# Window attention: paired row-maximum scores, denominators spread by DMA, and the product with the reciprocals on GpSimd

## The chip, the cores and the metric

The program runs on one core of one Trainium2 chip. The metric is the device time of one execution in microseconds (us). The engines are TensorE (PE in the rows, its weight loads PEld), VectorE (DVE), ScalarE (ACT), GpSimd (POOL) and SyncE (SP, which here only issues DMAs). A queue name with a q (SPq, ACTq, POOLq) stands for the engine's own instruction stream that issues DMAs.

## The reference

The input x is 2 images of 96 channels, 256x256. The part that the change touches most is window attention: after a layer norm the image is cut into 19x19 = 361 overlapping windows of 16x16 positions (step 14), and each window of both images goes through a 4-head attention (queries and keys 16 wide per head, values 24):

```
q = (y @ wq); k = (y @ wk); v = (y @ wv)            # 4 heads
scores = einsum('bhnd,bhmd->bhnm', q, k) / sqrt(hd_q)
attn = softmax(scores, axis=-1)
out = einsum('bhnm,bhmd->bhnd', attn, v)
tok = out @ wproj + tok
```

The overlaps are averaged. Then follow an MLP with a GELU and a 5x5 depthwise convolution over 192 hidden channels, and a clustering layer, each with its normalisation.

## The kernel before, in words

The program is a row of stages, one after the other: statistics, norm1, attention (`stage_attend`), expand (`stage_expand`, first MLP product and GELU), convolution (`stage_conv`), contract, a small affine stage, and cluster. Intermediate tensors lie in HBM between stages: `y_normed`, `attended`, `hidden`, `hidden_sum`.

In attention one iteration handles one window of both images (512 positions), 361 in all, software-pipelined: in step t the engines work on windows t+2 (projections), t (scores for the row maximum), t-1 (scores for the softmax) and t-2 (output). Each engine runs its own list of instructions in order and waits on semaphores (`after`), so the order in each `step` function is fixed by hand, four steps per turn of the hardware loop.

The scores must come out nearly as exact as float32 from bf16 products. Queries and keys are therefore split into three bf16 parts (`parts` 0, 1, 2: the rounded value, the rounded rest, and the rest of the rest). ScalarE writes part 0 (`qk_hi`), VectorE the rest (`qk_rest`), ScalarE part 1 (`qk_mid`, L608), GpSimd part 2 (`split`, `qk_lo`, L747). SP then stacks six combinations of parts on the partitions of `qs` and `ks` by 12 DMAs (L468, L471), each 64 source partitions to 16 destination partitions times 4 heads, 1 KB a row.

The scores are computed twice. First query by key (`s_unit`, L487, eight units of two matmuls, 96 stacked rows) into `psS`, whose row maxima VectorE takes (`reduce`, L665, eight per step, two `psS` halves in turn). The negated maxima go through a transpose (L524), a copy to `nmt` and a DMA on ScalarE's queue (L595) into two further rows of `qs`. Then key by query (`t_unit`, L497, 98 rows, maximum already subtracted), and ScalarE takes the exponential (L588) into `pr`. `pv` (L509) multiplies with the values and, in a 25th column of each head, gives the denominators. ScalarE copies the result to `os_` (L605). One matmul with the constant `denom` (L549) spreads each head's denominator over its 32 rows, ScalarE takes logarithm and exponential for the reciprocal (L614, L616), VectorE multiplies (L693), and the output projection follows (L573). GpSimd adds the window into the strip `av` (`gather`).

In `stage_expand` SP loads two tensors per tile and stores `hidden` (L945) with rows of 528 bytes. In `stage_conv` SP per hidden channel loads `hin` (L1115, 4752 contiguous bytes per partition), four pieces of band table (L1117) and stores the sum `z` (L1123).

Of the kernel before, what the change touches and what calls it, by code (L numbers as in the profile page):

```python
# [26 lines left out]
P = 128  # L27
# [30 lines left out]
def constants():  # L58
# [11 lines left out]
    denom = np.zeros((P, P), np.float32)  # L70
    for h in range(HEADS):
        denom[h * VW + DV, h * VW:(h + 1) * VW] = 1.0
    onecols = np.zeros((1, P), np.float32)
    onecols[0, DV::VW] = 1.0
# [5 lines left out]
    return dict(c_pairs=pairs, c_fold=fold, c_batch=batch, c_same=same, c_headc=headc, c_first=first, c_ident=ident, c_groups=groups, c_centre=centre, c_mean=mean, c_denom=denom, c_onecols=onecols)  # L80
# [123 lines left out]
def stage_affine(nc, e, gain, shift, tag):  # L204

    NT = HW // T
    with ExitStack() as ctx:
# [6 lines left out]
        std = sb("std", [C, B])  # L214
        pm = ctx.enter_context(nc.psum_tensor(f"{tag}_pm", [C, 2, T], F32))
        done = ctx.enter_context(nc.semaphore(f"{tag}_done"))
        rooted = ctx.enter_context(nc.semaphore(f"{tag}_rooted"))
        summed = ctx.enter_context(nc.semaphore(f"{tag}_summed"))
        block = ctx.enter_context(nc.Block())

# [18 lines left out]
        @block.tensor  # L239
        def _(pe):  # L240
            pe.wait_ge(done, 2)
            nc.tensor.matmul(pm[:, 0, 0:B], e.groups[:], mv[:, :, 0], start=True, stop=True).then_inc(summed, 1)
            pe.wait_ge(done, 6)
            nc.tensor.matmul(pm[:, 1, 0:B], e.groups[:], spread[:], start=True, stop=True).then_inc(summed, 1)
# [132 lines left out]
def stage_attend(nc, e):  # L377
# [15 lines left out]
    KQ = 6 * DQ  # L393
    KM = KQ + 2
    U = 4
    SC = PS * W
    with ExitStack() as ctx:
# [4 lines left out]
        def sem(name):  # L402
# [8 lines left out]
        w_in = sb("w_in", [C, 2 * QK + C])  # L411
        n1w, n1b = sb("n1w", [C, 1]), sb("n1b", [C, 1])
        denom = sb("denom", [P, P])
# [12 lines left out]
        rcp = sb("rcp", [P, T2])  # L426
        pw = sb("pw", [C, T2])
        psS = ctx.enter_context(nc.psum_tensor("at_psS", [P, 2, T], F32))
# [4 lines left out]
        w_loaded, w_done, w_bias, ready = sem("w_loaded"), sem("w_done"), sem("w_bias"), sem("ready")  # L433
        y_in, staged, a_out = sem("y_in"), sem("staged"), sem("a_out")
# [5 lines left out]
        t_mm, t_exp, pv_mm, o_sb, d_mm, d_ln, d_rcp, o_n, p_mm, p_sb, acc, fin = (  # L440
            sem(n) for n in ("t_mm", "t_exp", "pv_mm", "o_sb", "d_mm", "d_ln", "d_rcp", "o_n", "p_mm", "p_sb", "acc", "fin"))
# [7 lines left out]
        def _(sp):  # L449
            wsrc = ((w_in[:, 0:QK], a["L0_conv_wq"]), (w_in[:, QK:2 * QK], a["L0_conv_wk"]),  # L450
                    (w_in[:, 2 * QK:], a["L0_conv_wv"]), (denom[:], a["c_denom"]),
# [8 lines left out]
            def step(t, m, has):  # L460
                n = (m + 2) % U
# [11 lines left out]
            pipeline(sp, NP, U, 2, 0, step)  # L473

        NST = 6 * 2 * 16

        @block.tensor
        def _(pe):
            pe.wait_ge(w_done, 1)
            nc.tensor.matmul(psM[C:C + 1, 0:2 * QK + C], n1b[:], w_in[:], start=True, stop=True).then_inc(w_bias, 1)  # L480
            pe.wait_ge(w_done, 6)

            def s_unit(t, m, u):
                b, nt, hp = u // 4, u // 2 % 2, u % 2
                after(pe, s_max, 8, t, u - 1)
                for h in (2 * hp, 2 * hp + 1):
                    mm = nc.tensor.matmul(psS[:, u % 2, (h % 2) * TOK:(h % 2 + 1) * TOK],  # L487
                                          qs[0:KQ, m, h, b * TOK + nt * P:b * TOK + nt * P + P],
                                          ks[0:KQ, m, h, b * TOK:(b + 1) * TOK], start=True, stop=True)
                mm.then_inc(s_mm, 1)  # L490
# [11 lines left out]
            def pv(t, m, b):  # L502
                after(pe, t_exp, 4, t, 2 * b + 2)
                if b == 0:
                    after(pe, v_sb, 1, t, 1)
                    after(pe, d_ln, 1, t)
# [8 lines left out]
            def step(t, m, has):  # L515
                n, l, o = (m + 2) % U, (m - 1) % U, (m - 2) % U
                if has(t - 1):

                    if has(t + 1):
                        after(pe, v_sb, 1, t + 1, 1)  # L520
                    if has(t - 3):
                        after(pe, p_sb, 1, t - 3, 1)
# [3 lines left out]
                if has(t):  # L526
                    pe.wait_ge(stacked[m], stack_count(t, m, U) * NST)
                    s_unit(t, m, 0)
                    s_unit(t, m, 1)
# [6 lines left out]
                if has(t):  # L536
                    s_unit(t, m, 2)
                if has(t - 2):
                    pv(t - 2, o, 1)
                if has(t):  # L540
                    s_unit(t, m, 3)
                if has(t):
                    s_unit(t, m, 4)
                if has(t - 1):
                    pe.wait_ge(maxrow[l], stack_count(t - 1, l, U) * 16)
                    t_unit(t - 1, l, 0)
# [3 lines left out]
                if has(t):  # L550
                    s_unit(t, m, 5)
# [7 lines left out]
                if has(t - 1):  # L559
                    t_unit(t - 1, l, 1)  # L560
                if has(t):
                    s_unit(t, m, 6)
# [1280 lines left out]
```

## Time and profile before

| what | value |
|---|---|
| median of 3 runs | 9726.7 us (9717.39 to 9735.26) |
| the profiled execution | 9715.73 us, span 9714.1 us |
| PE busy | 8491.1 us (87%) |
| DVE busy | 6046.7 us (62%) |
| ACT busy | 5531.9 us (57%) |
| POOL busy | 1820.9 us (19%) |
| attention stage | first stacking DMA at 709.3 us, last exponential started at 4453.8 us |
| expand | about 4516 to 5656 us |
| convolution | about 5679 to 6526 us |

Busy times of the page leave out the time in which an engine issues DMAs. SP therefore has no busy time on the page at all: what its queue does is read from the timeline, where each `SPq` row is one issue (or a run of issues of one line) with its own duration, and from the waits of the queue.

### The profile page before, as it was taken

The page shows a single profiled execution, that of the slowest core. Times are in us where ns is not written, and L with a number is a line of the kernel's source. Part 1 is how long each engine was busy: PE and PEld are TensorE (multiplying, and loading weights), DVE is VectorE, ACT ScalarE, POOL GpSimd, SP SyncE. Part 2 cuts the span into 40 slices and gives each one's busy share as a digit, 9 for nine tenths or more (in the row PEclk, how much of TensorE's full clock was granted, in tenths as well). Part 3 has the DMA queues.
Part 4 walks back from the last instruction along what each step waited for, and adds up shares of the span by engine and source line. Part 5 has one row for each costly group of instructions (what it writes and reads, how often), then busy time and mean ns, then how long its engine had stood idle before and what let it go on. Part 6 is the DMA issues. An engine that isn't in the chain of part 4 may idle for free. (4 is left out here: it accounts for less than half of the span.)

```text
span 9714.1 us, 166508 instructions
## 1 busy us (share of the span) xinstructions
PE 8491.1 (87%) x47619; PEld 4250.7 (44%) x47619; DVE 6046.7 (62%) x11587; ACT 5531.9 (57%) x8674; POOL 1820.9 (19%) x2460
## 2 busy tenths in 40 slices
PE   2979999999999999996888879986766999989998
PEld 1325555555555555552322335542222555545554
DVE  6347777777777777774344446653334777757776
ACT  2976777777777777775888842221112444434444
POOL 0002333333333333332000012223332000000000
PEclk9989999999999999998999999997777999989999
DMA  7653333333333333323888889999997011111110
GB/s 270 201 173 94 115 108 101 103 113 110 102 101 113 114 101 102 109 96 99 197 197 192 197 228 306 307 290 274 285 273 208 26 52 52 39 39 52 52 52 26
DMA packets 1072225, 1376.88 MB, mean 142 GB/s; under 512 B 120994, under 2 KB 892258, under 8 KB 1053346
## 3 DMA queue, kind: packets, MB, share of 16 engines
q1 hardware_dynamic: 1029216, 1263.12, 45.2%
q0 software_dynamic: 30672, 110.12, 4.2%
q10 hardware_dynamic: 12274, 2.96, 0.1%
q8 instruction: 21, 0.34, 0.0%
q14 instruction: 42, 0.34, 0.0%
HBM read 655.98 MB, written 432.93 MB: 112 GB/s over the span
## 5 line engine op out<-in xcount | busy, mean ns | idle before, releaser
L665 DVE TENSOR_REDUCE at_mx<-at_psS 128x2 f32<-128x512 f32 x2888 | 1895.7, 688 | 378.7 <-PE at_psS L487 309.1
L588 ACT ACTIVATE at_pr<-at_psT 128x1024 f32<-128x1024 f32 x1444 | 1439.1, 1022 | 516.6 <-PE at_psT L497 516.6
L487 PE MATMUL at_psS<-at_ks,at_qs 96*128 96x256 bf16 x5776 | 997.9, 274 | 5.4 <-DMA at_ks<-at_parts 3.0
L497 PE MATMUL at_psT<-at_qs,at_ks 98*128 98x256 bf16 x5776 | 873.9, 273 | 97.4 <-DMA at_qs<-at_nmt 97.4
L1263 PE MATMUL ct_ps<-ct_zin,ct_w 96*96 96x512 f32 x1024 | 627.1, 781 | 291.2 <-DVE ct_out L1302 252.4
L1146 PE MATMUL cv_ps<-cv_hin,cv_band 128*128 128x390 f32 x2304 | 779.6, 496 | 87.5 <-POOL cv_band L1134 79.6
L487 PEld LDWEIGHTS at_psS<-at_ks,at_qs 96*128 96x128 bf16 x5776 | 506.5, 98 | 626.9 <-DVE at_mx L665 359.3
L509 PE MATMUL at_psO<-at_pr,at_vs 128*32 128x256 f32 x11552 | 773.0, 385 | 2.1 <-ACT at_pr L588 2.1
L1177 DVE TENSOR_TENSOR cv_z<-cv_d,cv_hin 64x1152 f32<-64x1152 f32 x384 | 539.4, 1405 | 315.5 <-ACT cv_d L1162 309.5
L497 PEld LDWEIGHTS at_psT<-at_qs,at_ks 98*128 98x128 bf16 x5776 | 522.4, 97 | 339.4 <-issue 281.5
L1146 PEld LDWEIGHTS cv_ps<-cv_hin,cv_band 128*128 128x128 f32 x2304 | 427.8, 190 | 439.6 <-POOL cv_band L1134 71.2
L747 POOL TENSOR_TENSOR at_parts<-at_rest,at_parts 128x512 f32 (+1 forms) x361 | 416.5, 1154 | 1082.7 <-ACT at_parts L608 1082.5
L1573 ACT ACTIVATE cl_fsq<-cl_ps_p 128x512 f32<-128x512 f32 x512 | 305.8, 597 | 543.2 <-PE cl_ps_p L1450 543.1
L1450 PE MATMUL cl_ps_p<-cl_g,cl_wft 97*128 97x512 f32 x1024 | 553.7, 624 | 44.8 <-ACT cl_g L1567 44.7
L1162 ACT ACTIVATE cv_d<-cv_ps,cv_bias 128x1170 f32<-128x1170 f32 x192 | 237.4, 1237 | 605.8 <-PE cv_ps L1146 493.6
L1276 ACT ACTIVATE ct_res<-ct_xin,ct_shift,ct_gain 96x1024 f32<-96x1024 f32 x128 | 151.7, 1232 | 755.4 <-DMA ct_ain<-attended 755.4
L1450 PE MATMUL cl_ps_p<-cl_g,cl_wvt 97*128 97x512 f32 x1024 | 577.2, 647 | 0.3
L972 PE MATMUL ex_ph<-ex_yt,ex_w1n 96*96 96x512 f32 x1024 | 516.7, 630 | 59.4 <-ACT ex_hid L1007 59.3
L1134 POOL COPY cv_band<-cv_bandr 128x256 f32<-128x256 f32 x192 | 219.3, 1142 | 1800.5 <-DMA cv_bandr<-taps_padded 1796.0
L1302 DVE TENSOR_TENSOR ct_out<-ct_ps,ct_res 96x512 f32<-96x512 f32 x256 | 159.5, 680 | 583.8 <-DMA x<-ct_out 534.2
L1263 PEld LDWEIGHTS ct_ps<-ct_zin,ct_w 96*96 96x96 f32 x1024 | 214.5, 217 | 703.6 <-issue 430.9
L509 PEld LDWEIGHTS at_psO<-at_pr,at_vs 128*32 128x32 f32 x11552 | 301.3, 109 | 485.1 <-ACT at_pr L588 282.7
(205 smaller groups left out, 14842.4 us busy)
## 6 DMA issues: line engine op xcount, KB each, us to landing
at_qs<-at_parts SPq DMA_DIRECT2D x2166, 64.0 KB, 2.5
at_ks<-at_parts SPq DMA_DIRECT2D x2166, 64.0 KB, 2.5
hidden<-ex_hid SPq DMA_DIRECT2D x144, 792.0 KB, 9.6
cv_hin<-hidden SPq DMA_DIRECT2D x192, 594.0 KB, 4.8
hidden_sum<-cv_z SPq DMA_DIRECT2D x192, 576.0 KB, 4.4
ct_zin<-hidden_sum SPq DMA_DIRECT2D x126, 768.0 KB, 15.7
at_ys<-y_normed POOLq DMA_DIRECT2D x152, 384.0 KB, 5.0
stats_xin<-x SPq DMA_DIRECT2D x24, 2048.0 KB, 7.1
```

The lines of the kernel that those rows point to most:

```text
L487: mm = nc.tensor.matmul(psS[:, u % 2, (h % 2) * TOK:(h % 2 + 1) * TOK], qs[0:KQ, m, h, b * TOK + nt * P:b * TOK + nt * P + P], ks[0:KQ, m, ...
L497: mm = nc.tensor.matmul(psT[:, u % 2, h % 2, kt * TOK:(kt + 1) * TOK], ks[0:KM, m, h, b * TOK + kt * P:b * TOK + kt * P + P], qs[0:KM, m, ...
L509: mm = nc.tensor.matmul(psO[h * VW:(h + 1) * VW, b * TOK:(b + 1) * TOK], vs[:, m, b * 2 + kt, h * VW:(h + 1) * VW], pr[:, 2 * b + h // 2, ...
L588: nc.scalar.activation(pr[:, u].rearrange("p h k n -> p h (k n)"), psT[:, u % 2, :, :], ACT.Exp).then_inc(t_exp, 1)
L665: nc.vector.tensor_reduce(mx[:, 2 * hp:2 * hp + 2, b * 2 + nt], psS[:, u % 2, :].rearrange("p (h k) -> p h k", h=2), AX.X, ALU.max).then_i ...
L747: nc.gpsimd.tensor_tensor(part[:, 2, :], rest[:], part[:, 1, :], ALU.subtract).then_inc(qk_lo, 1)
L972: nc.tensor.matmul(ph[:, k % 2, :], w1n[:, k % 2 * C:(k % 2 + 1) * C], yt[:, o, s * T:(s + 1) * T], start=True, stop=True).then_inc(h_mm, 1)
L1146: mm = nc.tensor.matmul(ps[:, m % 2, j, 0:JN * NO].rearrange("p (k b o) -> p (k b) o", k=JN, b=B), band[:, m, sh].rearrange("p s r -> p (s ...
L1177: nc.vector.tensor_tensor(z[rows, m].rearrange("p k b w -> p (k b) w"), d[rows, m % 2].rearrange("p j (q o) -> p (j q) o", o=WB + 1)[:, :, ...
L1263: mm = nc.tensor.matmul(ps[:, s, :], w2[:, k, :], zin[:, m, k, :, s, :], start=(k == 0), stop=(k == G - 1))
L1450: nc.tensor.matmul(ps_p[:, u % 2, :], w[:, f * P:(f + 1) * P], g[:, m, h * T:(h + 1) * T], start=True, stop=True).then_inc(S["p_mm"], 1)
L1573: nc.scalar.activation(fsq[:, m, f, h * T:(h + 1) * T], ps_p[:, u % 2, :], ACT.Square).then_inc(S["f_sq"], 1)
```

## The change: what it does

In attention:

- Row-maximum scores: only three leading part combinations (48 rows) are used. They are stacked for heads 0 and 1 on partitions 0 to 47 and for heads 2 and 3 on partitions 64 to 111; the other three combinations of a head stand in the other half. A unit is now four matmuls of 48 rows, alternating between the two halves, into both halves of `psS`; there are four units and four reductions of 1024 elements per partition, in place of eight of 512. A unit waits for the reduction of the unit before.
- The stacking takes 24 DMAs of 32 source partitions in place of 12 of 64.
- The DMA of the negated maxima moves from ScalarE's queue to the head of SP's step.
- The denominator matmul, its constant and its PSUM pass go. Four DMAs on SP spread one row of `os_` per head over 32 rows of `rb`; ScalarE takes logarithm and exponential there, one step later (t-3), and GpSimd multiplies (`divide`) in place of VectorE.
- Part 1 of the split is written by GpSimd in place of ScalarE.
- Before the loop two blocks of 32 partitions of `qs` and `ks` are set to zero; the tail has one step more.

Outside attention: `hidden` gets the layout (channel, strip, ...), so that a store has rows of 2112 bytes and a load of `hin` nine pieces of 528 bytes per partition; the store of `z` moves from SP to ScalarE's queue; the constant `groups` is loaded in the stage that uses it.

```
 @block.sync (attention)
+                n, l = (m + 2) % U, (m - 1) % U
+                if has(t - 1):
+                    after(sp, nmt_sb, 1, t - 1, 1)
+                    sp.dma_start(qs[KQ:KM, l, :, :], nmt[:, :]).then_inc(maxrow[l], 16)
+                if has(t - 2):
+                    after(sp, o_sb, 1, t - 2, 1)
+                    for h in range(HEADS):
+                        sp.dma_start(rb[h * VW:(h + 1) * VW, :],
+                                     os_[h * VW + DV:h * VW + DV + 1, :].unsqueeze(1).to_broadcast([1, VW, T2])).then_inc(spread, 16)
                 if has(t + 2):
                     after(sp, qk_lo, 1, t + 2, 1)
                     sp.nop().then_inc(e.passed, 1)
                     after(sp, t_mm, 4, t - 1)
-                    for row, part in enumerate((0, 0, 0, 1, 1, 2)):
-                        sp.dma_start(qs[row * DQ:(row + 1) * DQ, n],
-                                     parts[0:QK, n % 2, part, :]).then_inc(stacked[n], 16)
-                    for row, part in enumerate((0, 1, 2, 0, 1, 0)):
-                        sp.dma_start(ks[row * DQ:(row + 1) * DQ, n],
-                                     parts[QK:2 * QK, n % 2, part, :]).then_inc(stacked[n], 16)
+                    for pair in range(2):
+                        two, mine = slice(2 * pair, 2 * pair + 2), slice(pair * QK // 2, (pair + 1) * QK // 2)
+                        its = slice(QK + pair * QK // 2, QK + (pair + 1) * QK // 2)
+                        for row, (pq, pk) in enumerate(LEAD):
+                            at = slice(HALF * pair + row * DQ, HALF * pair + (row + 1) * DQ)
+                            sp.dma_start(qs[at, n, two, :], parts[mine, n % 2, pq, :]).then_inc(stacked[n], 16)
+                            sp.dma_start(ks[at, n, two, :], parts[its, n % 2, pk, :]).then_inc(stacked[n], 16)
+                        for row, (pq, pk) in enumerate(REST):
+                            at = slice(HALF * (1 - pair) + row * DQ, HALF * (1 - pair) + (row + 1) * DQ)
+                            sp.dma_start(qs[at, n, two, :], parts[mine, n % 2, pq, :]).then_inc(stacked[n], 16)
+                            sp.dma_start(ks[at, n, two, :], parts[its, n % 2, pk, :]).then_inc(stacked[n], 16)
...
 s_unit (TensorE)
-                b, nt, hp = u // 4, u // 2 % 2, u % 2
-                after(pe, s_max, 8, t, u - 1)
-                for h in (2 * hp, 2 * hp + 1):
+                b, hh = u // 2, u % 2
+                after(pe, s_max, 4, t, u)
+                for nt in range(2):
+                    for pair in range(2):
+                        rows, h = slice(HALF * pair, HALF * pair + KS3), 2 * pair + hh
...
 TensorE step
-                if has(t - 2):
-                    after(pe, o_sb, 1, t - 2, 1)
-                    nc.tensor.matmul(psO[:], denom[:], os_[:], start=True, stop=True).then_inc(d_mm, 1)
...
 ScalarE step
-                if has(t - 1):
-                    after(act, nmt_sb, 1, t - 1, 1)
-                    nc.scalar.dma_start(qs[KQ:KM, l, :, :], nmt[:, :]).then_inc(maxrow[l], 16)
+                if has(t - 3):
+                    after(act, spread, HEADS * 16, t - 3, HEADS * 16)
+                    nc.scalar.activation(rb[:], rb[:], ACT.Ln).then_inc(d_ln, 1)
+                    after(act, d_ln, 1, t - 3, 1)
+                    nc.scalar.activation(rb[:], rb[:], ACT.Exp, scale=-1.0).then_inc(d_rcp, 1)
...
 GpSimd
+                after(pool, qk_rest, 1, p, 1)
+                after(pool, qk_lo, 1, p)
+                nc.gpsimd.tensor_copy(part[:, 1, :], rest[:]).then_inc(qk_mid, 1)
                 after(pool, qk_mid, 1, p, 1)
                 nc.gpsimd.tensor_tensor(part[:, 2, :], rest[:], part[:, 1, :], ALU.subtract).then_inc(qk_lo, 1)
+            def divide(p):
+                after(pool, d_rcp, 1, p, 1)
+                after(pool, p_mm, 1, p)
+                nc.gpsimd.tensor_tensor(rcp[:], os_[:], rb[:], ALU.mult).then_inc(o_n, 1)
...
 expand, conv
-    e.hid = dram("hidden", (MLP, PH, RS, NS, B * PW))
+    e.hid = dram("hidden", (MLP, NS, PH, RS, B * PW))
-                    sp.dma_start(z3[bass.ds(t - 1, 1)].squeeze(0), z[:, o].rearrange("p k b w -> p k (b w)")).then_inc(stored[o], 16)
+                    nc.scalar.dma_start(z3[bass.ds(t - 1, 1)].squeeze(0), z[:, o].rearrange("p k b w -> p k (b w)")).then_inc(stored[o], 16)
```

The first place at which the order of instructions moves is SP's list in the attention loop. This is one step of it before (`at_parts` the split queries and keys, `at_qk_lo` the semaphore of the last part, `at_t_mm` that of the second scores):

```order
L96 REGISTER_ALU [waits at_qk_lo]
L468 DMA at_qs<-at_parts 16x4x512 [waits at_t_mm]
L468 DMA at_qs<-at_parts 16x4x512 x5
L471 DMA at_ks<-at_parts 16x4x512 x6
L96 REGISTER_ALU
```

The same step now, up to the second stacking DMA (`at_nmt` the transposed maxima, `at_rb` the spread denominators, `at_o_sb` the semaphore of the output copy `os_`):

```order
L470 DMA at_qs<-at_nmt 2x16x128 [waits at_nmt_sb]
L91 REGISTER_ALU
L474 DMA at_rb<-at_os 32x1x512 [waits at_o_sb]
L474 DMA at_rb<-at_os 32x1x512 x3
L91 REGISTER_ALU
L91 REGISTER_ALU [waits at_qk_lo]
L485 DMA at_qs<-at_parts 16x2x512 [waits at_t_mm]
L486 DMA at_ks<-at_parts 16x2x512
```

The list grew from 12 DMAs with one point of waiting to 1 + 4 + 24 with three; the last two rows stand for 24, since their like (lines L485, L486, L489, L490) follow 11 more times in pairs.

The second place is TensorE's list around the middle of a step. Before, the denominator matmul stands between the second scores of the window before and a unit of the first scores (`at_maxrow1` is the semaphore of the maxima's DMA):

```order
L96 ISA [waits at_maxrow1]
L497 MATMUL at_psT<-at_qs,at_ks 128x256 [waits at_t_exp]
L497 MATMUL at_psT<-at_qs,at_ks 128x256 x3
L549 MATMUL at_psO<-at_os,at_denom 128x512 [waits at_o_sb]
L96 REGISTER_ALU
L487 MATMUL at_psS<-at_ks,at_qs 128x256 [waits at_s_max]
L487 MATMUL at_psS<-at_ks,at_qs 128x256
```

Now, at the same place:

```order
L91 REGISTER_ALU [waits at_maxrow3]
L517 MATMUL at_psT<-at_qs,at_ks 128x256 [waits at_t_exp]
L517 MATMUL at_psT<-at_qs,at_ks 128x256 x3
L91 REGISTER_ALU
L507 MATMUL at_psS<-at_ks,at_qs 128x256 [waits at_s_max]
L507 MATMUL at_psS<-at_ks,at_qs 128x256 x3
```

The denominator matmul is gone, and a unit of first scores has four matmuls behind one wait for VectorE in place of two; TensorE still waits here for the maxima's DMA, which SP now issues.

## Rows read from the trace of the kernel before

**Rows 1.** Busy time by stretch: norm1, attention, expand, convolution, contract; clock, DMA share, GB/s last.

```profile
core 0: us, PE busy (x) PEld busy (x) DVE busy (x) ACT busy (x) POOL busy (x), PEclk, DMA share, GB/s
170.00:640.00 470.00, 445.05 (x995) 152.05 (x996) 182.44 (x247) 442.08 (x744) 0.00 (x0) 0.98 0.66 205
...
1740.00:2740.00 1000.00, 954.87 (x7627) 530.90 (x7624) 735.46 (x1351) 707.15 (x965) 348.48 (x591) 1.00 0.34 108
...
4560.00:5100.00 540.00, 462.73 (x988) 159.21 (x987) 217.23 (x244) 480.04 (x680) 0.00 (x0) 0.96 0.83 195
...
5700.00:6100.00 400.00, 371.19 (x1104) 203.99 (x1103) 257.90 (x184) 113.54 (x92) 108.17 (x92) 1.00 1.01 304
...
7000.00:7400.00 400.00, 278.61 (x453) 95.21 (x452) 138.57 (x224) 66.38 (x56) 126.42 (x28) 0.74 1.04 278
```

**Rows 2.** Timeline of attention, SP's and ScalarE's issues and one matmul: start, us, engine.

```profile
2001.04 4.35 SPq L471 DMA_DIRECT2D at_ks<-at_parts  x6
...
2003.07 0.62 ACTq L595 DMA_DIRECT2D at_qs<-at_nmt  x1
...
2006.94 0.61 PE L497 MATMUL at_psT<-at_qs,at_ks 98*128 98x256 bf16 x4 [0.89 <-DMA at_qs<-at_nmt]
...
2008.34 3.73 SPq L468 DMA_DIRECT2D at_qs<-at_parts  x6
...
2012.11 4.32 SPq L471 DMA_DIRECT2D at_ks<-at_parts  x6
...
2014.08 0.62 ACTq L595 DMA_DIRECT2D at_qs<-at_nmt  x1
```

**Rows 3.** Line L468: duration of one issue in ns, minimum, median, maximum; landing.

```profile
L468 SPq DMA_DIRECT2D at_qs<-at_parts x2166: 547/594/1516, 709.3 to 4425.1; - x197
...
DMA to landing us min/median/max: 2.4/2.5/3.4
```

**Rows 4.** What SP's queue waited for in attention: us in total, times, longest.

```profile
SPq L464 <- POOL at_parts L747: 781.5, 356, 4.0
```

**Rows 5.** Issues of other lines, duration in ns: minimum, median, maximum.

```profile
L595 ACTq DMA_DIRECT2D at_qs<-at_nmt x361: 620/621/1272, 729.4 to 4445.5; - x181
...
L945 SPq DMA_DIRECT2D hidden<-ex_hid x144: 591/1169/4000, 4561.3 to 5656.3; - x144
...
L1117 SPq DMA_DIRECT2D cv_bandr<-taps_padded x768: 316/326/1182, 5679.2 to 6511.7; - x192
...
L1123 SPq DMA_DIRECT2D hidden_sum<-cv_z x192: 372/418/2244, 5701.1 to 6526.2; - x192
...
L1080 SPq DMA_DIRECT2D cv_bias<-L_conv_dw_b x1: 444/444/444, 5665.6 to 5665.6; - x1
```

**Rows 6.** Groups of instructions in attention: busy us, mean ns of one.

```profile
L487 PE MATMUL at_psS<-at_ks,at_qs 96*128 96x256 bf16 x5776 | 997.9, 274 | 5.4 <-DMA at_ks<-at_parts 3.0 <-DVE at_mx L665 2.4
...
L549 PE MATMUL at_psO<-at_os,at_denom 128*128 128x512 f32 x722 | 370.0, 593 | 0.7 <-ACT at_os L605 0.7
...
L665 DVE TENSOR_REDUCE at_mx<-at_psS 128x2 f32<-128x512 f32 x2888 | 1895.7, 688 | 378.7 <-PE at_psS L487 309.1
L690 DVE COPY at_vs<-at_psM 128x512 f32<-128x512 f32 x361 | 249.9, 692 | 111.0 <-PE at_psM L556 111.0
L693 DVE TENSOR_TENSOR at_rcp<-at_os,at_rcp 128x512 f32<-128x512 f32 x361 | 248.8, 689 | 13.8 <-ACT at_rcp L616 13.8
...
L747 POOL TENSOR_TENSOR at_parts<-at_rest,at_parts 128x512 f32 (+1 forms) x361 | 416.5, 1154 | 1082.7 <-ACT at_parts L608 1082.5
```

**Rows 7.** The setting of constants before the loop, from the timeline.

```profile
679.87 6.88 DVE L638 MEMSET at_ks<- 2x8192 bf16 x1 [1.66 <-issue]
```

**Rows 8.** What SP's queue waited for in the convolution.

```profile
SPq L1115 <- DVE cv_z L1177: 24.4, 35, 5.9
```

**Rows 9.** DMA issues of the page, convolution: KB each, median us to landing.

```profile
cv_hin<-hidden SPq DMA_DIRECT2D x192, 594.0 KB, 4.8
hidden_sum<-cv_z SPq DMA_DIRECT2D x192, 576.0 KB, 4.4
```

More of the change, by code:

```diff
@@ L505, in pv @@
                     after(pe, v_sb, 1, t, 1)
-                    after(pe, d_ln, 1, t)
+                    after(pe, o_sb, 1, t)
                 for kt in range(2):
@@ L520, in step @@
                         after(pe, v_sb, 1, t + 1, 1)
-                    if has(t - 3):
-                        after(pe, p_sb, 1, t - 3, 1)
+                    if has(t - 4):
+                        after(pe, p_sb, 1, t - 4, 1)
                     after(pe, nm2, 1, t - 1, 1)
@@ L572, in step @@
                         after(pe, nmt_sb, 1, min(t, NP))
+                        if has(t - 4):
+                            after(pe, p_sb, 1, t - 4, 1)
                     nc.tensor.matmul(psM[0:C, :], wp[:], rcp[:], start=True, stop=True).then_inc(p_mm, 1)
@@ L575, in step @@
                     pv(t - 1, l, 0)
-                if has(t - 1):
                     t_unit(t - 1, l, 3)
-            pipeline(pe, NP, U, 2, 2, step)
+            pipeline(pe, NP, U, 2, 3, step)
         @block.scalar
@@ L625, in step @@
                     exp(t - 1, 3)
-            pipeline(act, NP, U, 2, 2, step)
+            pipeline(act, NP, U, 2, 3, step)
         @block.vector
@@ L684, in step @@
                 if has(t):
-                    for u in range(3, 6):
-                        reduce(t, u)
+                    reduce(t, 1)
                 if has(t + 2):
@@ L817, in slot @@
                 p = i * NW + j
+                if not fixed(p) or p >= LAG:
+                    divide(p - LAG)
                 if not fixed(p) or 1 <= p <= NP:
@@ L1119, in step @@
                                              [[PH, RS], [TQ * PH, 2], [1, RS * PH]])).then_inc(loaded[m], 16)
-                if has(t - 1):
-                    o = (m - 1) % U
-                    after(sp, added, 2, t)
-                    sp.dma_start(z3[bass.ds(t - 1, 1)].squeeze(0), z[:, o].rearrange("p k b w -> p k (b w)")).then_inc(stored[o], 16)
-            pipeline(sp, MLP, U, U, 1, step)
-            for m in range(U):
-                sp.wait_ge(stored[m], 16 * (MLP // U))
+            pipeline(sp, MLP, U, U, 0, step)
         @block.gpsimd
@@ L1157, in step @@
             def step(t, m, has):
-                after(act, added, 2, t - 1)
-                after(act, c_mm, 1, t, 1)
-                act.nop().then_inc(e.passed, 1)
-                bias_c = bias[:, t:t + 1] if isinstance(t, int) else bias[:, bass.ds(t, 1)]
-                nc.scalar.activation(d[:, m % 2], ps[:, m % 2, :, 0:JN * NO], ACT.Gelu, bias=bias_c).then_inc(c_act, 1)
-            pipeline(act, MLP, U, 0, 0, step)
+                if has(t):
+                    after(act, added, 2, t - 1)
+                    after(act, c_mm, 1, t, 1)
+                    act.nop().then_inc(e.passed, 1)
+                    bias_c = bias[:, t:t + 1] if isinstance(t, int) else bias[:, bass.ds(t, 1)]
+                    nc.scalar.activation(d[:, m % 2], ps[:, m % 2, :, 0:JN * NO], ACT.Gelu, bias=bias_c).then_inc(c_act, 1)
+                if has(t - 1):
+                    o = (m - 1) % U
+                    after(act, added, 2, t)
+                    nc.scalar.dma_start(z3[bass.ds(t - 1, 1)].squeeze(0), z[:, o].rearrange("p k b w -> p k (b w)")).then_inc(stored[o], 16)
+            pipeline(act, MLP, U, 0, 1, step)
+            for m in range(U):
+                act.wait_ge(stored[m], 16 * (MLP // U))
         @block.vector
```

139 lines of the change are left out of this document (61 added, 78 removed).

## The prediction

> **What bounds the kernel now.** I read the stretches first, to see which stage the change can move. Attention fills some 3,700 us; there TensorE is busy 955 of 1000 us, VectorE 735, ScalarE 707, GpSimd 348, and the DMA engines only a third of the time [rows 1]. The reader is to see two things: TensorE looks like the bound, and the queue that issues DMAs has no column at all. So the second view was the timeline of SP's own queue. Per window it issues six stacking DMAs in 3.73 us, the next six start 3.77 us after the first, and those take 4.32 [rows 2]; that is 8.09 us. The stage's pace follows from the first and last issue of line L468: (4425.1 - 709.3 - 3.1) / 360 = 10.31 us per window [rows 3]. The third view, the waits of SP's queue, closes the account: 781.5 / 356 = 2.20 us per window for the last part of the split [rows 4], and 8.09 + 2.20 = 10.29. SP is thus full to 78% with issues alone, in a stage in which the page gives it no busy time.
>
> Two more things are to be seen in the rows on issues. One issue of this kind takes 594 ns, never under 547 [rows 3], and the first of a run is no cheaper than the rest, so it isn't a full queue that holds them. And while ScalarE issues its own DMA of 0.62 us at 2003.07, SP's run of six takes 4.35 us in place of 3.73 [rows 2]: issues of the two queues exclude each other.
>
> **The change, part by part.**
>
> *SP's list in attention.* It removes 12 issues and adds 24 + 1 + 4. For the 24 stacking DMAs the trace has no row with 32 source rows. Bounds: what an issue costs in the convolution, 0.326 us, where both sides of the transfer have the same rows [rows 5], plus the gap of 3.77 / 6 - 0.594 = 0.034 us: 0.36 us; and from above what one costs in the slower runs now, 4.32 / 6 = 0.72 us. Three kinds of transfer in the trace have sides that are cut differently: the stacking (64 rows to 16 partitions, 594 ns), the maxima (32 rows to 2 partitions, 8 KB, 620 ns) and the stores of hidden (1536 pieces, at least 591 ns) [rows 3, 5]. Their rows, pieces and bytes differ by large factors and their price hardly. The new ones (32 rows to 16 partitions times 2 heads) are cut differently too, so I take the price of now, 0.628 us with its gap: 24 x 0.628 = 15.07 us. The maxima's DMA costs SP 0.62 + 0.03 = 0.65 us, at the head of its step. The four that spread one row to 32 partitions have a nearest row in the bias of the convolution, one HBM row spread to all partitions: 444 ns [rows 5], so 4 x 0.48 = 1.92 us (bounds 4 x 0.36 and 4 x 0.65). With 0.1 us for the added points of waiting the list takes 15.07 + 0.65 + 1.92 + 0.1 = 17.74 us. That is longer than the pace of now, so SP's list becomes the pace: 17.74 - 10.31 = 7.43 us more, times 361 windows = +2,682 us.
>
> The Trainium skill, "DMA: Bandwidth & Descriptors", section "Issuing engines are not separate DMA queues", says that the sequencer's time to initiate a DMA is usually small relative to the DMA itself. By that rule the added issues would cost nothing and only TensorE's savings would remain. The trace doesn't agree here: 0.594 us is a quarter of the 2.5 us to landing, and twelve in a row take 8.09 of 10.31 us.
>
> *Do SP's waits come on top?* I say no. Behind SP's wait for `o_sb` stand the spreads and all stacking of that step; TensorE needs that stack two steps later, ScalarE the spreads one step later. The output product behind `os_` and the projection behind the split stand in TensorE's list ahead of its wait for the maxima, so they run while SP still issues the stack of the step before. From the maxima's issue to the next one it takes 2014.08 - 2003.07 = 11.0 us now [rows 2], under 17.74; when SP comes round, the next maxima are ready. This cover gone would cost up to the 2.20 us of now.
>
> *TensorE* loses the denominator product, 370.0 / 361 = 1.02 us per window, and at best half of the first scores, 997.9 / 361 / 2 = 1.38 us [rows 6]. *VectorE* loses a multiplication of 0.69 us; its four reductions of 1024 elements cost between four and eight of now, 2.75 to 5.50 us per window. *ScalarE* loses an issue and a conversion of about 0.6 us each. *GpSimd* gains a multiplication of the shape of its subtraction, 1.15 us [rows 6], and a conversion that I bound by the same: at most 348.5 / 97 + 2.3 = 5.9 us per window, 97 windows fitting in that stretch. All of it lies beside an SP that is busy 17.74 us, so it counts nothing. Were SP's price to vanish, TensorE's 1.02 to 2.40 us would be the gain.
>
> *Before and after the loop.* Two more blocks are set; one block of that length takes 6.88 us whatever its partitions [rows 7] and TensorE and GpSimd wait for the setting: +14 us. One more step in the tail holds a landing of 2.5 us and some operations of about 1 us each: +10 us.
>
> *Expand.* Stores of 2112 bytes in place of 528 ease the DMA engines, which are at 0.83, but ScalarE is busy 480 of 540 us [rows 1]. Bounds: 0, and its idle 11% of some 1,140 us, -125 us. The idle lies around a chain through TensorE, so I take -20 us.
>
> *Convolution.* The DMA engines are at 1.01 and SP hardly waits (24.4 us in the stage), so both are full, and TensorE with 371 of 400 us nearly so [rows 1, 8]. Taking the `z` store (0.42 us) off SP can gain at most TensorE's idle 7% of 847 us, -60 us; on ScalarE, busy 114 of 400 us, it is hidden. Against it, `hin` now comes in 1152 pieces of 528 bytes. In norm1 an engine moves 205 / (0.66 x 16) = 19.4 GB/s, 27 ns for 528 bytes. In expand it is 195 / (0.83 x 16) = 14.7; with the loads, nearly half the bytes, at 19.4, the stores' pieces cost about 44 ns. If loads in such pieces cost that too, it is 17 x 1152 / 16 = 1.2 us per channel, +230 us over 192. The nearest row is the `z` store itself, 1152 pieces of 512 bytes, which lands in 4.4 us beside 4.8 for the long rows [rows 9]: no dearer. I take 0.
>
> *Sum* on the profiled execution of 9715.7 us: +2,682 + 14 + 10 - 20 + 0 = +2,686, so 12,400 us. The median of the runs is 11 us above the profiled one, which changes nothing in this.
>
> **The rivals.**
>
> 1. *The price of an issue has a fixed part and one by rows.* Fixed 0.326 us, the rest halved with 32 of 64 rows: 0.46 + 0.034 = 0.494 us. 24 x 0.494 + 0.65 + 1.92 + 0.1 = 14.5 us, +4.2 x 361 = +1,520, about 11,240 us. Against it: the 32 rows of the maxima cost 620 ns.
>
> 2. *The other side: the price goes wholly with the rows.* Half of 0.594, with the gap 0.33 us: 24 x 0.33 + 0.65 + 4 x 0.33 + 0.1 = 10.0 us. Then SP's list is 0.3 us shorter than the pace of now, TensorE's shorter list lets it be followed, and the kernel gains 0.3 x 361 = 108 us: about 9,610 us. It decides at a mean price of 10.31 / 29 = 0.355 us per issue: above that slower, below faster. For it speaks only that the new DMAs are half as big; against it rows of 32 KB with 316 ns at least, and the maxima.
>
> 3. *SP's waits stay on top of its issues*, 2.20 us a window as now. TensorE, much idle, may be granted less clock (0.74 in contract, where it is busy 70% [rows 1]), and its half of the step would then no longer fit behind SP's. 19.9 us, +9.6 x 361 = +3,480, about 13,200 us.
>
> **How the numbers follow.** Forecast 0.75, rival 1 0.11, rival 2 0.08, rival 3 0.06. The range 11,150 to 12,950 us takes in rival 1 and the forecast with its bounds (spreads at 0.36 to 0.65 us, stacking down to 0.55 and up to 0.65 us with the gap, convolution up to +230), and leaves out rivals 2 and 3, 0.14. The forecast alone: 11,700 to 12,900 us. A measurement of this kernel tells about 0.2% from no change. Rival 2 splits into 0.05 faster and 0.03 the same, since its gain is 1% at best; everything else is slower, 0.92.
>
> **What would show it.** In the profile after: SP's queue in attention without gaps, waits for the split near zero; stacking issues of about 594 ns; a pace near 17.7 us; TensorE's busy share near half, waiting for the maxima's DMA or the stacks; GpSimd under 6 us per window. Norm1, contract and cluster unchanged, expand and convolution within some tens of us. It is wrong if a stacking issue of 32 rows takes under 0.45 us, or if SP's queue shows waits of over 1 us per window.

## The result, and the profile after

The kernel became slower: 14,119.1 us in the median of four runs (14,114.6 to 14,138.7) against 9,731.0 us of the kernel before on the same chip, a ratio of 1.451 [1.449, 1.454]. The profiled execution has a span of 14,112.5 us, 4,398 us more than before.

Measured from one of the first transfers of a stage to that of the next, attention takes 8,258.9 us in place of 3,852.7 (+4,406), expand 1,121.3 in place of 1,149.0 (-28), the convolution 854.9 in place of 864.9 (-10), contract with what follows it up to the cluster stage 957.4 in place of 926.9 (+30). Norm1 and cluster stand where they stood. So nearly all that is to be explained lies in attention. These are the stretches of the profile after that answer to [rows 1] (norm1, attention, expand, convolution, in the same columns):

```profile
core 0: us, PE busy (x) PEld busy (x) DVE busy (x) ACT busy (x) POOL busy (x), PEclk, DMA share, GB/s
170.00:640.00 470.00, 445.05 (x997) 152.35 (x998) 182.43 (x247) 442.18 (x745) 0.00 (x0) 0.99 0.67 206
2800.00:3800.00 1000.00, 532.76 (x3402) 219.10 (x3404) 297.50 (x397) 304.12 (x398) 241.49 (x355) 0.67 0.40 59
9000.00:9500.00 500.00, 421.23 (x936) 144.62 (x934) 206.74 (x234) 453.47 (x644) 0.00 (x0) 1.00 0.71 200
10200.00:10600.00 400.00, 374.87 (x1117) 207.88 (x1117) 266.02 (x187) 114.96 (x93) 91.51 (x93) 1.00 1.10 309
```

The reader is to see a stage in which no engine is the bound: TensorE fell from 955 to 533 us of 1000, the others are under 31%. The DMA engines moved 59 GB/s where they moved 108, and yet are busier, 0.40 where it was 0.34. That last pair is the row on which most of the miss hangs.

What bounds the stage is the queue without a column. This is one window of SP's own issues, from the timeline (start, duration, line; x4 are four issues in a row); it answers to [rows 2]:

```profile
3006.69 0.65 SPq L470 DMA_DIRECT2D at_qs<-at_nmt  x1
3007.38 3.15 SPq L474 DMA_DIRECT2D at_rb<-at_os  x4
3010.80 2.06 SPq L485 DMA_DIRECT2D at_qs<-at_parts  x1
3012.92 1.88 SPq L486 DMA_DIRECT2D at_ks<-at_parts  x1
3014.85 0.69 SPq L485 DMA_DIRECT2D at_qs<-at_parts  x1
3015.58 0.59 SPq L486 DMA_DIRECT2D at_ks<-at_parts  x1
...
3028.60 0.59 SPq L490 DMA_DIRECT2D at_ks<-at_parts  x1
3029.71 0.66 SPq L470 DMA_DIRECT2D at_qs<-at_nmt  x1
```

The stacking issues come every 0.63 us up to 3028.60, almost without a gap. The four spreads take 3.15 us, and the two stacking issues behind them, which are 0.59 us long elsewhere, last 2.06 and 1.88 us. The next fence has the durations of three of the lines (minimum, median, maximum in ns, first and last start), and the landing of the spreads, which is the answer to [rows 3]:

```profile
L470 SPq DMA_DIRECT2D at_qs<-at_nmt x361: 647/654/683, 764.4 to 8835.1; - x181
...
L474 SPq DMA_DIRECT2D at_rb<-at_os x1444: 502/590/1312, 781.4 to 8854.9; - x181
...
DMA to landing us min/median/max: 4.7/5.8/8.1
...
L489 SPq DMA_DIRECT2D at_qs<-at_parts x2166: 591/592/1253, 721.7 to 8812.4; - x197
```

From the first and the last issue of L470 the pace is (8835.1 - 764.4) / 360 = 22.42 us per window, where the kernel before has 10.3 [rows 3]. That is 12.1 us more, and times 361 it gives 4,370 of the 4,406 us. SP's waits, 781.5 us in [rows 4], have come down to the first line below (us in total, times, longest) and a single one of 53.8 us at the start of the loop, and TensorE is the one that waits:

```profile
SPq L485 <- PE at_psT L517: 165.1, 357, 0.7
...
PE at_psT L517 <- DMA at_qs<-at_nmt: 3376.9, 360, 12.2
```

### The profile page after: what moved, and what is told of

Read it like the earlier page. It is cut to its first block and busy times, and to the rows that moved or that the text cites. A ratio compares the mean times of both kernels' runs of the same rounds, so it can differ in the third digit from the quotient of the medians.

```text
span 14112.5 us, 167193 instructions
## 1 busy us (share of the span) xinstructions
PE 9226.0 (65%) x46897; PEld 4041.6 (29%) x46897; DVE 5743.7 (41%) x9784; ACT 5363.9 (38%) x8313; POOL 2472.3 (18%) x3182
## 2 busy tenths in 40 slices
DMA packets 1241427, 1471.84 MB, mean 104 GB/s; under 512 B 213394, under 2 KB 984530, under 8 KB 1222546
## 5 line engine op out<-in xcount | busy, mean ns | idle before, releaser
L517 PE MATMUL at_psT<-at_qs,at_ks 114*128 114x256 bf16 x5776 | 1372.0, 386 | 3380.4 <-DMA at_qs<-at_nmt 3376.9
L670 DVE TENSOR_REDUCE at_mx<-at_psS 128x4 f32<-128x1024 f32 x1444 | 1764.0, 1222 | 3956.8 <-PE at_psS L507 3935.7
L517 PEld LDWEIGHTS at_psT<-at_qs,at_ks 114*128 114x128 bf16 x5776 | 592.0, 124 | 4115.2 <-issue 3927.9
L772 POOL TENSOR_TENSOR at_av<-at_av,at_pw 96x64 f32 (+1 forms) x342 | 134.2, 392 | 5082.3 <-ACT at_pw L625 5082.3
L529 PE MATMUL at_psO<-at_pr,at_vs 128*32 128x256 f32 x11552 | 971.1, 465 | 3.3 <-ACT at_pr L598 3.3
L507 PE MATMUL at_psS<-at_ks,at_qs 48*128 48x256 bf16 x5776 | 722.8, 340 | 145.7 <-DVE at_mx L670 131.1
L584 PE MATMUL at_psM<-at_rcp,at_wp 128*96 128x512 f32 x722 | 690.2, 1060 | 13.4 <-POOL at_rcp L754 13.4
L679 DVE COPY at_nmt<-at_psM 32x128 bf16<-32x128 bf16 x361 | 76.7, 212 | 1235.2 <-PE at_psM L543 1235.2
L754 POOL TENSOR_TENSOR at_rcp<-at_os,at_rb 128x512 f32<-128x512 f32 x361 | 456.4, 1264 | 617.5 <-ACT at_rb L607 608.0
L562 PE MATMUL at_psM<-at_wv,at_xw 97*128 97x128 f32 x2888 | 411.5, 286 | 199.9 <-DVE at_rest L685 199.9
```

The source lines that it names most:

```text
L507: mm = nc.tensor.matmul(psS[:, pair, nt * TOK:(nt + 1) * TOK], qs[rows, m, h, b * TOK + nt * P:b * TOK + nt * P + P], ks[rows, m, h, b * T ...
L517: mm = nc.tensor.matmul(psT[:, u % 2, h % 2, kt * TOK:(kt + 1) * TOK], ks[0:KM, m, h, b * TOK + kt * P:b * TOK + kt * P + P], qs[0:KM, m, ...
L529: mm = nc.tensor.matmul(psO[h * VW:(h + 1) * VW, b * TOK:(b + 1) * TOK], vs[:, m, b * 2 + kt, h * VW:(h + 1) * VW], pr[:, 2 * b + h // 2, ...
L584: nc.tensor.matmul(psM[0:C, :], wp[:], rcp[:], start=True, stop=True).then_inc(p_mm, 1)
L670: nc.vector.tensor_reduce(mx[:].rearrange("p (a k) g -> p a k g", a=2)[:, :, hh, 2 * b:2 * b + 2], psS[:].rearrange("p a (n k) -> p a n k" ...
L754: nc.gpsimd.tensor_tensor(rcp[:], os_[:], rb[:], ALU.mult).then_inc(o_n, 1)
```

## The experiments

The prediction had SP's list as the new pace and gave it 17.74 us; it measured 22.42. Three theories for the 4.7 us: **A**, a spread that reads one row of SBUF 32 times is slow in the DMA engines, its work backs up, and SP's next issues are held; **B**, so many transfers in flight hold the issues, whatever they read; **C**, something else in the step, such as the lower clock of TensorE, sets the pace. In all that follows the pace is read from the first and last issue of the maxima's transfer, as above. The times of e1 to e4, e9 and e10 are of one execution each. The kernel before took 9,758 to 9,780 us beside these runs, and eleven executions of it on one chip lie within 0.4% of each other.

**e1: the spreads read 32 different rows.** Same transfers, bytes and destinations.

```
-  os_[h * VW + DV:h * VW + DV + 1, :].unsqueeze(1).to_broadcast([1, VW, T2])
+  os_[h * VW:(h + 1) * VW, :]
-  nc.scalar.activation(rb[:], rb[:], ACT.Ln)
+  nc.scalar.activation(rb[:], rb[:], ACT.Ln, bias=1.0, scale=0.0)
```

> The four spreading DMAs per window read 32 different rows in place of one row 32 times; number, bytes and place in SP's list stay (the denominators are not spread, the division is by 1). Theory A (the repeated read of one partition's row is slow, the queue backs up and holds SP's next issues): the two held issues of 1.9 to 2.1 us fall to 0.59, SP's list is 24 x 0.634 + 0.70 + 4 x 0.4 to 0.63 + 0.5 = 18 to 18.9 us, the kernel about 12,500 to 12,850 us. Theory B (29 DMAs per window fill the queue, whatever they read): unchanged, 22.4 us per window, 14,100 us. Theory C (SP only waits; TensorE at a clock of 0.67 sets the pace): unchanged, 14,100 us.

Measured: 12,821 us, pace (7568.5 - 774.5) / 360 = 18.87 us. The stretch of attention, in the columns of [rows 1]:

```profile
2800.00:3800.00 1000.00, 641.29 (x4081) 263.00 (x4080) 357.00 (x477) 364.65 (x477) 290.17 (x428) 0.70 0.26 71
```

SP's timeline from the maxima on:

```profile
3005.27 0.66 SPq L470 DMA_DIRECT2D at_qs<-at_nmt  x1
3005.97 2.45 SPq L474 DMA_DIRECT2D at_rb<-at_os  x4
3008.69 0.58 SPq L485 DMA_DIRECT2D at_qs<-at_parts  x1
3009.32 0.58 SPq L486 DMA_DIRECT2D at_ks<-at_parts  x1
```

The durations of the spreads' issues (ns), and their landing:

```profile
L474 SPq DMA_DIRECT2D at_rb<-at_os x1444: 507/590/602, 791.5 to 7582.4; - x181
...
DMA to landing us min/median/max: 1.9/2.0/3.5
```

With as many transfers no issue is held, the landing falls from 5.8 to 2.0 us and the DMA share from 0.40 to 0.26 at more GB/s. A stands; B falls, and C as well, since only the source rows and the logarithm's constant were changed, and the pace fell by 3.55 us. A second thing is to be seen: both sides of these spreads are now cut alike, 32 rows to 32 rows, and an issue still costs 590 ns. The prediction's reason for that price, sides cut differently, does not hold.

**e2: no spreads at all.** ScalarE takes logarithm (of the constant 1) and exponential at the same place, so the division by the denominators is left out.

```
-                if has(t - 2):
-                    after(sp, o_sb, 1, t - 2, 1)
-                    for h in range(HEADS):
-                        sp.dma_start(rb[h * VW:(h + 1) * VW, :], ...
```

> The four spreading DMAs are left out; ScalarE and GpSimd do the same work on os_ itself, dividing by 1. Theory A: SP's list is 24 x 0.634 + 0.70 + 0.3 = 16.2 us, the kernel about 14,119 - 6.2 x 361 = 11,880 us, and the difference to the run with 32 rows is the plain issue price of four DMAs, 1.6 to 2.5 us per window. Theory C: still about 22 us per window, 14,000 us.

Measured: 11,956 us, pace (6685.8 - 775.6) / 360 = 16.42 us. The stretch of attention, and then SP's timeline around the maxima:

```profile
2800.00:3800.00 1000.00, 733.48 (x4685) 300.31 (x4685) 408.38 (x546) 418.90 (x548) 329.99 (x492) 0.74 0.25 68
```

```profile
3013.34 0.59 SPq L485 DMA_DIRECT2D at_ks<-at_parts  x1
3013.98 0.65 SPq L470 DMA_DIRECT2D at_qs<-at_nmt  x1
3014.89 0.57 SPq L480 DMA_DIRECT2D at_qs<-at_parts  x1
```

The three paces split the 22.42 us: 16.42 for stacking and maxima, 18.87 - 16.42 = 2.45 for four plain issues (which is what the timeline of e1 shows for them), and 22.42 - 18.87 = 3.55 for reading one row. The DMA shares say where the last part comes from: 0.40 x 16 x 22.42 = 144 us of DMA-engine time per window after, 0.26 x 16 x 18.87 = 79 in e1, 0.25 x 16 x 16.42 = 66 without spreads. The shares are rounded, so a difference of two of these is good to some 3 us. So 128 written rows cost about 13 us of engine time when each has its own source row and about 78 when 32 share one: some 0.1 and 0.6 us per row.

**e9: the spreads read one row of HBM.** This parts "one row" from "one row of SBUF". The edit is to the changed kernel, and the logarithm has the constant 1 as in e1.

```
-  os_[h * VW + DV:h * VW + DV + 1, :].unsqueeze(1).to_broadcast([1, VW, T2])
+  e.x[0][h:h + 1, 0:T2].to_broadcast([VW, T2])
```

> The changed kernel with the four spreads reading one row of the kernel's input in HBM (2 KB, repeated to 32 partitions) in place of one row of os_; the logarithm gets the constant 1, so the division by the denominators is left out. With 32 different rows of SBUF the pace was 18.87 us per window, with one SBUF row 22.42. If what is slow is the repeated read of one SBUF partition's row, an HBM row costs no more than plain issues: no stacking issue is held, an issue takes 0.33 to 0.60 us, pace 17.7 to 18.9 us, 12,400 to 12,830 us. If any single repeated row is slow, wherever it lies, the next stacking issues are held again and the pace is 20 to 22.5 us, 13,250 to 14,150 us.

Measured: 12,611 us, pace (7349.7 - 775.1) / 360 = 18.26 us. SP's timeline at the spreads, then the durations and the landing of these, and the stretch of attention:

```profile
3009.35 1.79 SPq L474 DMA_DIRECT2D at_rb<-x  x4
3011.41 0.61 SPq L485 DMA_DIRECT2D at_qs<-at_parts  x1
```

```profile
L474 SPq DMA_DIRECT2D at_rb<-x x1444: 310/421/432, 792.1 to 7364.7; - x181
...
DMA to landing us min/median/max: 1.8/2.0/3.5
```

```profile
2800.00:3800.00 1000.00, 655.16 (x4197) 269.77 (x4197) 367.33 (x491) 374.57 (x492) 302.33 (x446) 0.71 0.27 76
```

Nothing is held, landing is 2.0 us, an issue costs 421 ns, and the engines are busy 0.27 x 16 x 18.26 = 79 us per window, as in e1. One row repeated to 32 partitions is cheap from HBM and dear from SBUF. It also shows that the prediction read its nearest row rightly, 444 ns for a repeated HBM row [rows 5]: it was the nearest row of another memory.

**e10: eight rows of SBUF, each four times.** The edit is again to the changed kernel, with the logarithm's constant 1.

```
-  os_[h * VW + DV:h * VW + DV + 1, :].unsqueeze(1).to_broadcast([1, VW, T2])
+  os_[h * VW:h * VW + 8, :].unsqueeze(1).to_broadcast([8, 4, T2])
```

> The changed kernel with each spread reading eight rows of os_, each repeated to four partitions, in place of one row repeated to 32; the logarithm gets the constant 1, so the division is left out. If the cost grows with how often one partition's row is read (landing 2.0 us with one read per row, 5.8 with 32), four reads lie near the lower end: landing 2.0 to 2.6 us, no issue held, pace 18.9 to 19.2 us, 12,820 to 12,950 us. If the repeating pattern itself is slow, whatever the number of rows, landing is again near 5.8 us, the next issues are held and the pace is near 22.4 us, some 14,100 us.

Measured: 13,430 us, pace (8164.7 - 771.4) / 360 = 20.54 us: neither of the two. In SP's timeline the four issues take 3.31 us, more than plain ones, and the stacking behind them is held a little:

```profile
3015.77 3.31 SPq L474 DMA_DIRECT2D at_rb<-at_os  x4
3019.40 0.81 SPq L485 DMA_DIRECT2D at_qs<-at_parts  x1
3020.25 1.11 SPq L486 DMA_DIRECT2D at_ks<-at_parts  x1
```

The stretch of attention, and the page's count of packets:

```profile
2800.00:3800.00 1000.00, 579.50 (x3716) 238.51 (x3708) 325.90 (x435) 331.54 (x434) 267.27 (x397) 0.69 0.30 69
...
DMA packets 1229874, 1471.77 MB, mean 110 GB/s; under 512 B 201842, under 2 KB 972978, under 8 KB 1210994
```

The DMA engines are busy 0.30 x 16 x 20.54 = 99 us per window, 33 above e2, which is about 0.26 us per written row, between the 0.1 and 0.6 from above. The run is not a clean step between e1 and the changed kernel, though. The packets show that the pattern changed more than the rows: 1,241,427 in the changed kernel, 1,229,874 here, eight fewer per spread. The Trainium skill, "DMA: Bandwidth & Descriptors", section "Rules for kernel authors", says that an outermost dimension of fewer than 16 confines a transfer to at most that many DMA engines; eight rows outermost would be eight engines, which agrees with eight packets fewer, though no row here shows which engines ran. So the cost per repeated read isn't settled by it, only that four reads of a row lie between one and 32. Why a row of SBUF is slow to read 32 times no run shows.

**e4: the same one-row spreads, issued by ScalarE's queue.**

```
 sp:  -  for h in range(HEADS): sp.dma_start(rb[...], os_[one row] ...)
 act: +  for h in range(HEADS): nc.scalar.dma_start(rb[...], os_[one row] ...)   # behind the copy to os_
```

> The four spreading DMAs with one source row as in the changed kernel, issued from ScalarE's queue right after its copy to os_, in place of SP's. If the hold is in SP's own queue: SP's list 16.2 to 16.7 us, the kernel 11,900 to 12,100 us. If the DMA engines or what the two queues share are held: SP's stacking issues next to the spreads are long again, 20 to 22.4 us per window, 13,300 to 14,100 us.

Measured: 13,463 us, pace (8163.5 - 774.7) / 360 = 20.52 us, so 4.1 us over e2 although SP's list is that of e2. SP's queue, with ScalarE's four issues starting at 3008.63:

```profile
3008.63 4.51 ACTq L615 DMA_DIRECT2D at_rb<-at_os  x4
...
3010.33 1.49 SPq L485 DMA_DIRECT2D at_ks<-at_parts  x1
3012.33 0.74 SPq L470 DMA_DIRECT2D at_qs<-at_nmt  x1
3013.35 1.11 SPq L480 DMA_DIRECT2D at_qs<-at_parts  x1
3014.51 2.65 SPq L481 DMA_DIRECT2D at_ks<-at_parts  x1
```

SP's issues are long as before, though SP did not issue the spreads. A part of the 4.1 us may be that issues of the two queues take turns, as [rows 2] showed for single ones: four plain issues were worth 2.45 us above. But the issue of 2.65 us starts at 3014.51, when ScalarE's four have ended (3008.63 + 4.51 = 3013.14), so it is held by the transfers, and what backs up is shared by the two queues. How the 4.1 us divide between the two is open. The Trainium skill, "DMA: Bandwidth & Descriptors", section "Issuing engines are not separate DMA queues", says that transfers of all issuing engines interleave on the same 16 engines; the rows agree, though they don't show which engine ran what.

The next runs ask what is left of the change once SP's list is no longer the bound.

**e3: only the leading half of the stacking, no spreads.** Twelve issues of 32 rows; the other combinations of the scores are left out, and their rows are set to zero before the loop.

```
-                        for row, (pq, pk) in enumerate(REST): ... 12 more transfers
-        NST = 2 * 6 * 2 * 16
+        NST = 6 * 2 * 16
```

> As the run without spreads, and of the 24 stacking DMAs only the 12 of the leading parts (the second scores lose three of their six products; matmuls, shapes and all else stay). By the price of an issue SP's list is 12 x 0.634 + 0.70 + 0.3 = 8.6 us and SP is no longer the bound. If issues are the whole loss, the pace falls to 8.6 to 11 us and the kernel to 9,100 to 10,000 us; below 10.31 us per window the rest of the change would have gained. Theory C: about 22 us per window, 14,000 us.

Measured: 10,239 us, pace (5000.9 - 750.5) / 360 = 11.81 us, still slower than before and above what was expected, though SP's list is only some 8.6 us. The maxima's place in the list is the reason, seen in the timeline of VectorE and SP: the maxima are ready at 3010.74, and their transfer is issued at 3013.60, behind the stack.

```profile
3010.53 0.21 DVE L671 COPY at_nmt<-at_psM 32x128 bf16<-32x128 bf16 x1 [1.46 <-PE at_psM L534]
...
3012.89 0.59 SPq L481 DMA_DIRECT2D at_ks<-at_parts  x1
3013.60 0.65 SPq L470 DMA_DIRECT2D at_qs<-at_nmt  x1
```

**e5: e3 with the maxima's transfer back on ScalarE's queue.**

```
 sp:  -  sp.dma_start(qs[KQ:KM, l, :, :], nmt[:, :])
 act: +  nc.scalar.dma_start(qs[KQ:KM, l, :, :], nmt[:, :])
```

> As e3 (no spreads, 12 stacking DMAs of the leading parts), with the DMA of the maxima back on ScalarE's queue. In e3 the pace is 11.8 us although SP's list is 8.6: the maxima wait up to 3 us behind the stacking. Theory 'maxima behind the stack': the pace falls to 9.8 to 10.6 us, the kernel to 9,500 to 9,800 us. Rival 'the rest' (one psS for all units, GpSimd's longer chain to the last part of the split): stays at 11.5 to 12 us, 10,150 to 10,300 us.

Measured: 9,810 us, ratio 1.0055 [1.0034, 1.0076], pace (4542.0 - 747.3) / 360 = 10.54 us. The queue was worth 11.81 - 10.54 = 1.27 us per window. And with SP down to twelve stacking issues, paired scores, GpSimd's product and part of the split and the missing denominator matmul together gain nothing. TensorE and its weight loads wait, each some 0.8 to 1.1 us per window, for VectorE's reductions and for the split:

```profile
PEld at_psM L550 <- ACT at_parts L605: 407.1, 360, 3.0
PEld at_psS L495 <- DVE at_mx L662: 389.2, 368, 1.9
...
PE at_psM L550 <- DVE at_rest L677: 313.6, 360, 1.5
```

**e6: the kernel before, with the maxima's transfer alone moved to the head of SP's step.**

```
 act: -  nc.scalar.dma_start(qs[KQ:KM, l, :, :], nmt[:, :])
 sp:  +  sp.dma_start(qs[KQ:KM, l, :, :], nmt[:, :])     # ahead of the step's stacking
```

> The kernel before, with this one DMA moved: the maxima go from SP at the head of its step, ahead of its wait for the split, in place of ScalarE's queue. Theory 'maxima behind the stack': SP's list is 8.1 + 0.65 us and the maxima of a window can't be issued before the stack of the step before is, which itself waits for the split; pace 11 to 12.5 us, the kernel 9,980 to 10,500 us. Rival: SP has 2.2 us free per window and the move costs nothing, 9,700 to 9,780 us.

Measured: 10,447 us, ratio 1.071 [1.069, 1.073], pace (5145.5 - 745.8) / 360 = 12.22 us. It is the edit of e5 the other way, and it costs 1.9 us per window at 12 stacking issues of 64 rows, with SP not full. After, that cost is covered by SP's full list; the prediction, which asked only what it adds to that list, could not see it.

**e8: the kernel before, with the product with the reciprocals alone moved to GpSimd.**

```
 dve:  -  nc.vector.tensor_tensor(rcp[:], os_[:], rcp[:], ALU.mult)
 pool: +  nc.gpsimd.tensor_tensor(rcp[:], os_[:], rcp[:], ALU.mult)
```

> The kernel before, only with the product with the reciprocals on GpSimd (just ahead of the window's addition to the strip) in place of VectorE. GpSimd's product takes 1.15 to 1.26 us in place of 0.69 and the projection waits for it: +0.3 to +0.6 us per window where nothing else gives, 9,830 to 9,950 us. If VectorE's relief (0.69 us a window) counts instead: 9,500 to 9,700 us.

Measured: 9,834 us, ratio 1.0073 [1.0053, 1.0092], pace 10.54 us: 0.22 us per window more, the way that was expected but less than the 0.3 to 0.6. (The time lies in the expected range only because the kernel before took 9,758 us beside this run.) The product lies between ScalarE's reciprocals and TensorE's projection, and GpSimd takes 1,268 ns for what VectorE does in 689 [rows 6]. The projection's weight loads wait for it, as the second line below shows; in the kernel before they wait for VectorE's product, in the third line (us in total, times, longest):

```profile
L749 POOL TENSOR_TENSOR at_rcp<-at_os,at_rcp x361: 1258/1268/1284, 755.3 to 4548.9; 128x512 f32<-128x512 f32 x181
...
PEld at_psM L573 <- POOL at_rcp L749: 262.1, 359, 4.3
...
PEld at_psM L573 <- DVE at_rcp L693: 159.0, 356, 0.7
```

**e7: the kernel before, with two of the edits outside attention alone**: the layout of `hidden` and the `z` store on ScalarE's queue. The place where `groups` is loaded stays as before.

```
-    e.hid = dram("hidden", (MLP, PH, RS, NS, B * PW))
+    e.hid = dram("hidden", (MLP, NS, PH, RS, B * PW))
-                    sp.dma_start(z3[bass.ds(t - 1, 1)].squeeze(0), ...
+                    nc.scalar.dma_start(z3[bass.ds(t - 1, 1)].squeeze(0), ...
```

> The kernel before with the parts outside attention alone: hidden stored in rows of 2112 bytes and read in pieces of 528, and the store of z on ScalarE's queue. From the stages of the changed kernel: expand -28 us, convolution -10 us, contract +30 us, so 9,690 to 9,730 us. If contract's 30 us came from elsewhere, 9,690 us; if pieces of 528 bytes cost what stores of them seemed to, up to 9,950 us.

Measured: 9,701 us, ratio 0.9942 [0.9928, 0.9956], expand 1,123.6 us and convolution 862.6. It is faster than both kernels: the change held a gain of half a per cent, beside a loss of 45. The stores of `hidden` and the loads that now come in pieces, after (KB each, us to landing):

```profile
hidden<-ex_hid SPq DMA_DIRECT2D x144, 792.0 KB, 7.2
cv_hin<-hidden SPq DMA_DIRECT2D x192, 594.0 KB, 5.3
hidden_sum<-cv_z ACTq DMA_DIRECT2D x192, 576.0 KB, 6.6
```

## Why the prediction was wrong in size and right in kind

The direction, the bound and the way it comes about were right: SP's list of issues became the pace of attention, everything else went beside it, TensorE at 53% waits for the maxima's transfer. The forecast of 12,400 us and its upper end of 12,950 were too low by 1,719 and 1,169 us. Neither of the prediction's two signs of being wrong came up (a stacking issue takes 0.59 us, and SP's recurring wait is 0.46 us per window): neither of them watched the spreads.

*The step that failed* is the term "the four that spread one row to 32 partitions": 4 x 0.48 = 1.92 us, bounds 4 x 0.36 and 4 x 0.65. It measured 2.45 + 3.55 = 6.00 us per window, and 4.08 x 361 = 1,470 us of the miss are this term: 0.53 us per window for the issues, and 3.55 for the hold, which the prediction put at nothing. Two errors lie in it. The nearest row was a repeated row of HBM, whose price e9 confirms; a repeated row of SBUF was not in the trace, and the price of a plain SBUF to SBUF issue (0.59 us) was the better neighbour by the memories of its two sides. Worse, both bounds were prices of an issue alone. The transfer's own time in the DMA engines was left out, as though a transfer that nobody waits for could not cost anything; it came back as a longer issue of whatever stands next in the queue. The upper bound should have held a queue that backs up.

*The 24 stacking issues*, 0.628 us each with the gap: they come every 0.634 us, 592 ns long. Half the rows cost the same, and rivals 1 and 2, which let the price fall with the rows, are refuted by that row. The reason given for the price does not hold: e1 has the same 590 ns with both sides cut alike, and e9 has 421 with the source in HBM. So the figure came out right for another reason than the one given. By these rows the price goes with both sides lying in SBUF, but not with that alone: a store of `hidden` to HBM took at least 591 ns in pieces of 528 bytes [rows 5]. What makes it so no run showed. (The first issue of a step is a little cheaper in the kernel before, 547 ns, not the same as the rest, as the prediction read it; in the sum that is 0.05 us per window.) With the maxima (0.65 as forecast) and the points of waiting, which cost about 0.5 us rather than 0.1, SP's list without spreads is 16.42 us where the terms gave 15.82: 0.6 x 361 = 217 us of the miss.

*SP's waits don't come on top*: right, 165 us in the loop and 54 at its start. Rival 3 named a time that was nearer, 13,200 us, by a mechanism that did not happen; TensorE's granted clock did fall, from 1.00 to 0.67 in that stretch, a mean of its two levels (1.2 and 2.4 GHz). In the pace no cost of it is seen, since TensorE waits for the maxima's transfer 3376.9 / 360 = 9.4 us per window anyway.

*TensorE's gain were SP's price to vanish*, 1.02 to 2.40 us per window: not borne out. e5 comes near that case and is 0.2 us slower than before per window. The reductions of 1024 elements cost 1,222 ns, 4.9 us per window, inside the bounds; but first scores and reductions take turns on one buffer, and GpSimd's product, worth 0.22 us in e8, lies on the path. How much each has in e5 was not separated.

*Setting, tail and the other stages*: the two blocks are set in 3.5 us each, not 6.9, with elements of 4 bytes and half as many; attention's remainder over pace times windows is some 35 us for the 24 forecast. Expand gained 28 us (20 forecast) and the convolution 10 (0 forecast): pieces of 528 bytes at a DMA share of 1.10 cost nothing that can be seen, as the `z` store in [rows 9] had suggested. Contract with its neighbours lost 30 us, which was not forecast. With the old layout e6 took 947 us there and e8 949, with the new one e7 940.6, so the layout isn't the cause. The eight kernels with the changed kernel's contract took 922 (e3) to 975 us (e4) there, so 30 us is no more than the stage varies by between executions.

## What to carry to other kernels

A queue that issues DMAs is an engine: add up its issues at the price that the trace shows for the same two memories, and compare that list with the pace of the stage before anything else. A transfer that nobody waits for still has a price if it is slow: its time in the DMA engines can come back as longer issues of what is next, on either queue, so an upper bound must hold both. And a small transfer on which the critical engine waits should not stand behind a run of others, even in a queue that isn't full (7% here, by that one move).

## What the runs showed of the hardware

- One row of SBUF (2 KB) spread to 32 partitions lands in 5.8 us, four in flight; 32 different rows, or one row of HBM, in 2.0 us. Per written row that is about 0.6 us of DMA-engine time in place of 0.1.
- Such a backlog shows as longer issues (2.06 and 1.88 us in place of 0.59) and no wait row names it; it reaches the other engine's queue too (2.65 us on SP for ScalarE's spreads).
- An issue from SBUF to SBUF cost 0.59 to 0.65 us with 32 or 64 source rows and with sides cut alike or not (0.70 in the pattern of e10); from HBM to SBUF it cost 0.42 us for the same destination.
